# Layer 1 of a compressed interaction network: pairs of fields from four selected lists per block, and byte matrices cast by the transfers

## What was changed

Layer 1 takes four lists of fields per block instead of eight: each row holds four fields, and six chunks are the six pairs of lists. The rows are arranged so that each unordered pair of different fields occurs. Lists 0 to 2 are copied to SBUF by ScalarE; VectorE multiplies each with a later list in PSUM. The 39 squares, which these pairs do not hold, are computed from the input rows directly, split into head and rest, and mixed by two matmuls per block (head and rest of the squares with the head of the weights, then the squares' head with the rest of the weights). The byte matrices are an input of their own; four transfers from GpSimd's queue bring them from HBM and cast them to fp32r on the way. GpSimd clears the gap rows of the matrices before it issues them.

```diff
-RES_ROW = 32
-RES_TERMS = 3
-RES_PAIRS = F * (F + 1) // 2 - FULL * P
-RES_ROWS = (RES_TERMS - 1) * RES_ROW + RES_PAIRS
+SELECTS = 4
+FIXED = 3
+CYCLE = F - FIXED
+CHUNKS = [(0, 1), (0, 2), (1, 2), (0, 3), (1, 3), (2, 3)]
+FULL = len(CHUNKS)
 BW = N // 2
 NB = N // BW
 HEADS = 4
 HW = N // HEADS
 REST_ROW = 64
 ROWS_HL = REST_ROW + F
 ...
+AT_SQUARES = BW
+AT_SECOND = AT_SQUARES + M
+ROW_COLS = AT_SECOND + BW
+W0_PARTS = [(0, 1), (1, 2), (2, 4), (4, 6)]
 ...
-SHIFT_ORDER = [-1, 0, 1, 2, RES, 3, 4, 5]
-L1_ORDER = [0, 1, 2, 3, 4, RES, 5]
-SHIFTED = [(k, t) for k in range(NB) for t in SHIFT_ORDER]
-SHIFT_AT = {item: u for u, item in enumerate(SHIFTED)}
-AHEAD = 3
-TWO_SHIFTS = [(0, 0), (0, 5)]
-SEL_PARTS = [(-1, 0), (0, 1), (2, 4)]
-SEL_BY_DVE = (1, 2)
-SEL_BY_ACT = (4, PT)
-SYM_AFTER = [[], [0], [1, 2]]
-SPLIT = [(0, -1), (0, 0)]
-X_PARTS = [(0, AT_FIRST + BW), (AT_FIRST + BW, SEL + N)]
+SELECTED = [(k, i) for k in range(NB) for i in range(SELECTS)]
+SELECT_AT = {item: u for u, item in enumerate(SELECTED)}
+FIRST_SELECTS = [(0, 0), (0, 1), (0, 2)]
+SELECT_AFTER = {(0, 0): [(0, 3)], (0, 3): [(1, 0), (1, 1)], (0, 4): [(1, 2)], (0, 5): [(1, 3)]}
+SPLIT = [(0, 0), (0, 1)]
+SQUARES_AT = {(1, 3): 0, (1, 5): 1}
+SEL_PARTS = [(0, 2), (2, 4)]
+COPIES = [(0, 0, 0), (0, 0, 1), (0, 1, 0), (0, 1, 1), (0, 2), (1, 0), (1, 1), (1, 2)]
+COPY_AT = {item: u for u, item in enumerate(COPIES)}
+X_PARTS = [(0, BW), (BW, ROW_COLS)]
 X1L_AT = {(1, 1): 1}
 Y1_AT = {(2, 1): 1}
 ...
+def quadruples():
+
+    starts = [(F - FIXED, 0, 1, 5), (0, 2, 10, 17), (0, 3, 14, 23)]
+    rows = []
+    for i in range(CYCLE):
+        for block in starts:
+            rows.append([F - FIXED + i % FIXED if f >= CYCLE else (f + i) % CYCLE for f in block])
+    for g in range(CYCLE // 6):
+        six = [g + CYCLE // 6 * i for i in range(6)]
+        rows += [six[0:4], six[0:2] + six[4:6], six[2:6]]
+    fixed = list(range(CYCLE, F))
+    rows.append(fixed + fixed[:1])
+    rows += [[0] * SELECTS for _ in range(P - len(rows))]
+    return rows
+
 ...
-            def shift(k, t):
-
-                u = SHIFT_AT[k, t]
-                if (k, t) in SPLIT:
-                    pe.wait_ge(sel_ready, 2 * (SPLIT.index((k, t)) + 1))
+            def select_half(i, half):
+                at = slice(half * HW, (half + 1) * HW)
+                pe.matmul(split_bank[0, i][half][:, at], sel[:, i, :], xhl[:, at],
+                          start=True, stop=True).then_inc(select_full if half else half_full, 1)
+
+            def select(k, i):
+
+                if (k, i) in SPLIT:
+                    if i == 0:
+                        pe.wait_ge(sel_loaded[0], 2 * 16)
                     for half in range(2):
-                        at = slice(half * HW, (half + 1) * HW)
-                        if t < 0:
+                        if i == 0:
                             pe.wait_ge(rest_ready, half + 1)
-                        pe.matmul(split_bank(t, half)[:, at], sel[:, t + 1, :], xhl[:, at],
-                                  start=True, stop=True).then_inc(shift_full if half else half_full, 1)
+                        select_half(i, half)
                     return
-                if t < 0:
-                    pe.wait_ge(rest_ready, (k + 1) * HEADS // NB)
-                if k == 0 and t in [a for a, _ in SEL_PARTS]:
-                    pe.wait_ge(sel_ready, 2 * ([a for a, _ in SEL_PARTS].index(t) + 1))
-                if (k, t) == (0, SEL_BY_DVE[0]):
-                    pe.wait_ge(sel_dve_ready, 2)
-                if (k, t) == (0, RES):
-                    pe.wait_ge(sel_act_ready, 2)
-                if u >= len(shift_banks):
-                    was = SHIFTED[u - len(shift_banks)]
-                    if was[1] < 0:
-                        pe.wait_ge(base_ready, was[0] + 2)
-                    elif was[1] == RES:
-                        pe.wait_ge(res_ready, was[0] + 1)
-                    else:
-                        pe.wait_ge(z_ready, was[0] * FULL + was[1] + 1)
-                r = rows_of(max(t, 0))
-                pe.matmul(shift_bank(k, t)[0:r, :], sel[:, t + 1, 0:r], xhl[:, cols_of(k)],
-                          start=True, stop=True).then_inc(shift_full, 1)
+                if (k, i) == (0, SEL_PARTS[1][0]):
+                    pe.wait_ge(sel_loaded[1], 2 * 16)
+                if (k, i) == (1, 0):
+                    pe.wait_ge(rest_ready, HEADS)
+                if k:
+
+                    pe.wait_ge(rows_ready, [0, 1, 3, 4][i])
+                pe.matmul(select_bank[k, i][:, :], sel[:, i, :], xhl[:, cols_of(k)],
+                          start=True, stop=True).then_inc(select_full, 1)
+
+            def layer1_squares(k):
+
+                if k == 0:
+                    pe.wait_ge(w0sq_ready, 3)
+                pe.wait_ge(square_rest_ready, k + 1)
+                pe.matmul(l1out[k], w0sq[:, :], zsq[:, cols_of(k)], start=False, stop=False)
+                mm = pe.matmul(l1out[k], w0sq_rest[:, :], zsq[0:F, cols_of(k)], start=False, stop=(k == 0))
+                if k == 0:
+                    mm.then_inc(l1_done, 1)
 
             def layer1(k, t):
 
                 if k == 0 and t in [a for a, _ in W0_PARTS]:
                     pe.wait_ge(w0sym_ready, [a for a, _ in W0_PARTS].index(t) + 1)
-                if t == RES:
-                    if k == 0:
-                        pe.wait_ge(w0res_ready, 2)
-                    pe.wait_ge(res_ready, k + 1)
-                    pe.matmul(l1out[k], w0res[:, :], zres[:, cols_of(k)], start=False, stop=False)
-                    return
                 pe.wait_ge(z_ready, k * FULL + t + 1)
                 mm = pe.matmul(l1out[k], w0sym[:, t, :], z[:, t, cols_of(k)],
-                               start=(t == L1_ORDER[0]), stop=(t == L1_ORDER[-1]))
-                if t == L1_ORDER[-1]:
+                               start=(t == 0), stop=(k == 1 and t == FULL - 1))
+                if k == 1 and t == FULL - 1:
                     mm.then_inc(l1_done, 1)
 
 ...
-            for item in SHIFTED[:AHEAD]:
-                shift(*item)
+            for item in FIRST_SELECTS:
+                select(*item)
             keep_warm(vbank[2], WARM_GAP)
-            todo = SHIFTED[AHEAD:]
             for k in range(NB):
-                for t in L1_ORDER:
+                for t in range(FULL):
+                    if (k, t) in SQUARES_AT:
+                        layer1_squares(SQUARES_AT[k, t])
                     layer1(k, t)
-                    for _ in range(2 if (k, t) in TWO_SHIFTS else 1):
-                        if todo:
-                            shift(*todo.pop(0))
+                    for item in SELECT_AFTER.get((k, t), []):
+                        select(*item)
 ...
+            def copy_half(i, half):
 
                 at = slice(half * HW, (half + 1) * HW)
-                act.wait_ge(shift_full if half else half_full, 1)
-                act.activation(base[:, at], split_bank(-1, half)[:, at], ACT.Copy).then_inc(base_ready, 1)
-
-            def copy_base(k):
-                act.wait_ge(shift_full, SHIFT_AT[k, -1] + 1)
-                act.activation(base[:, cols_of(k)], shift_bank(k, -1)[:, :], ACT.Copy).then_inc(base_ready, 1)
-
-            def head_res(k):
-                act.wait_ge(res_full, k + 1)
-                act.activation(zres[:, cols_of(k)], shift_bank(k, RES)[0:RES_ROWS, :], ACT.Copy).then_inc(res_head_ready, 1)
+                if i and half:
+                    act.wait_ge(z_ready, 1)
+                elif i:
+                    act.wait_ge(half_z_ready, 1)
+                elif half:
+                    act.wait_ge(select_full, 1)
+                else:
+                    act.wait_ge(half_full, 1)
+                act.activation(rows[i][:, at], split_bank[0, i][half][:, at], ACT.Copy).then_inc(rows_ready, 1)
+
+            def copy_rows(k, i):
+
+                act.wait_ge(select_full, SELECT_AT[k, i] + 1)
+                if i:
+                    act.wait_ge(z_ready, k * FULL + [c for c, (_, b) in enumerate(CHUNKS) if b == i][-1] + 1)
+                act.activation(rows[i][:, cols_of(k)], select_bank[k, i][:, :], ACT.Copy).then_inc(rows_ready, 1)
+
+            def head_squares(k):
+                act.wait_ge(gap_ready, 3)
+                act.wait_ge(squares_ready, k + 1)
+                act.activation(zsq[0:F, cols_of(k)], squares[:, cols_of(k)], ACT.Copy).then_inc(square_head_ready, 1)
 
 ...
-            act.wait_ge(gap_ready, 2)
-            act.wait_ge(x_loaded[1], 16)
-            act.activation(sel_out(0, *SEL_BY_ACT), sel_in(*SEL_BY_ACT), ACT.Copy).then_inc(sel_act_ready, 1)
-            copy_half_base(0)
-            copy_half_base(1)
-            act.activation(sel_out(REST_ROW, *SEL_BY_ACT), sel_in(*SEL_BY_ACT), ACT.Copy).then_inc(sel_act_ready, 1)
+            copy_half(0, 0)
+            copy_half(0, 1)
+            copy_half(1, 0)
+            copy_half(1, 1)
             act.wait_ge(x_loaded[1], 16)
             head_x(2)
```

(210 more changed lines are left out.)

## What the kernel has to compute

```python
x0 = xk = inputs                      # (512, 39, 16)
for W in (f0, f1, f2):                # f0 (39*39, 128), f1 and f2 (128*39, 128)
    z = jnp.einsum('bfd,bgd->bfgd', x0, xk).reshape(b, f * g, d)
    cur = jnp.einsum('bpd,pm->bmd', z, W)
    outs.append(cur)
    xk = cur
return jnp.sum(jnp.concatenate(outs, axis=1), axis=-1)
```

## Where the time went without the edit

| | |
|---|---|
| median of 3 runs | 90.97 us (90.12 to 91.2) |
| the profiled execution | 89.83 us, its span 88.0 us |
| spans of the cores | 87.3 to 88.0 us, granted TensorE clock 1.00 on all |
| busy TensorE / VectorE / ScalarE / GpSimd | 83.7 / 68.5 / 52.6 / 65.0 us |
| chain that ended last | TensorE 81%, DMA 9% |
| DMA engines, share busy from 7 to 22 us | 0.98 to 1.00 |

### Profiler output for the unedited kernel

How to read it: one execution, slowest core, us unless ns; L and a number is a source line. 1 busy time by engine, 2 the same in 40 slices (tenths; PEclk the granted TensorE clock), 3 DMA queues, 4 the chain that set the end, 5 groups by cost and what they waited for, 6 DMA issues and landing times.

```text
span 88.0 us, 1663 instructions; the slowest of 8 cores (87.3 to 88.0 us)
## 1 busy us (share of the span) xinstructions
PE 83.7 (95%) x501; PEld 63.7 (72%) x501; DVE 68.5 (78%) x219; ACT 52.6 (60%) x164; POOL 65.0 (74%) x75
## 2 busy tenths in 40 slices
PE   5989989999999999999999999999999999999970
PEld 5955535435888887887888888788788788878660
DVE  4495756897388997997998698699599778899521
ACT  3682099590895597378287469647828748921310
POOL 1286989999968798779778968868995886896000
PEclk9999999999999999999999999999999999999999
DMA  1989999999998000000000000000000000000010
GB/s 29 176 197 281 274 296 325 301 305 328 339 332 296 37 0 0 0 0 15 4 0 0 7 0 0 0 0 0 4 0 0 0 0 0 0 4 7 0 30 7
DMA packets 3521, 7.91 MB, mean 90 GB/s; under 512 B 682, under 2 KB 1258, under 8 KB 3384
## 3 DMA queue, kind: packets, MB, share of 16 engines
q1 hardware_dynamic: 3460, 7.69, 29.8%
q10 hardware_dynamic: 52, 0.11, 0.4%
HBM read 7.70 MB, written 0.10 MB: 89 GB/s over the span
## 4 chain that ended last, share of the span: by engine, by line
PE 81%; DMA 9%; SPq 2%; DVE 2%; ACT 2%; issue 1%; DVEq 0%
PE vbank L363 9%; PE vbank L364 9%; PE vbank L365 9%; DMA w1raw<-w 9%; PE sbank L361 8%; PE sbank L360 8%; PE sbank L359 8%; PE Sbank L333 6%; PE Sbank L381 3%; PE vbank L361 3%; PE vbank L360 3%; PE vbank L359 3%; PE l1bank L400 3%; PE vbank L400 2%; SPq L269 2%; PE l1bank L381 1%
## 5 line engine op out<-in xcount | busy, mean ns | idle before, releaser
L618 DVE SCALAR_TENSOR_TENSOR acc<-vbank,xcol,acc 128x128 f32<-128x128 f32 x168 | 46.1, 342 | 6.4 <-PE vbank L365 5.9
L487 ACT ACTIVATE prod<-sbank,xcol 128x128 f32<-128x128 f32 x128 | 36.3, 370 | 16.7 <-PE sbank L361 16.3
L691 POOL TENSOR_TENSOR prod<-prod,prod 128x512 f32<-128x512 f32 x24 | 31.0, 1291 | 4.3 <-ACT prod L487 1.7
L363 PE MATMUL vbank<-w1h,x1l 128*128 128x512 f32 (+1 forms) x37 | 15.6, 421 | 0.0
L364 PE MATMUL vbank<-w1h,x1h 128*128 128x512 f32 (+1 forms) x37 | 14.1, 380 | 0.0
L365 PE MATMUL vbank<-w1l,x1h 128*128 128x512 f32 (+1 forms) x37 | 14.1, 380 | 0.0
L681 POOL TENSOR_TENSOR w1l<-w1raw,w1h 128x512 fp32r<-128x512 f32 (+1 forms) x10 | 12.2, 1255 | 0.1
L359 PE MATMUL sbank<-w1h,x1h 128*128 128x512 f32 x29 | 11.7, 404 | 0.0
L361 PE MATMUL sbank<-w1h,x1l 128*128 128x512 f32 x29 | 11.4, 393 | 0.0
L360 PE MATMUL sbank<-w1l,x1h 128*128 128x512 f32 x29 | 11.4, 392 | 0.0
L704 POOL TENSOR_TENSOR prod<-prod,acc 128x256 f32<-128x256 f32 x7 | 5.2, 736 | 4.9 <-DVE acc L618 4.9
(11 more groups left out here) (90 smaller groups left out, 113.6 us busy)
## 6 DMA issues: line engine op xcount, KB each, us to landing
w1raw<-w SPq DMA_DIRECT2D x9, 256.0 KB, 8.0
w2raw<-w SPq DMA_DIRECT2D x4, 512.0 KB, 14.7
xd<-xdiag SPq DMA_DIRECT2D x1, 1280.0 KB, 12.6
w2raw<-w SPq DMA_DIRECT2D x1, 448.0 KB, 16.1
w0pair<-w SPq DMA_DIRECT2D x1, 384.0 KB, 7.1
w0pair<-w SPq DMA_DIRECT2D x2, 128.0 KB, 4.0
w0pair<-w SPq DMA_DIRECT2D x1, 256.0 KB, 5.8
w1raw<-w SPq DMA_DIRECT2D x1, 192.0 KB, 8.4
```

Of the source, the lines that this page charges most:

```text
L363: pe.matmul(out, l, wh, start=True, stop=False)
L487: op = act.activation(out[:, e * M:(e + 1) * M], sbank[k % RING][:, e * M:(e + 1) * M], ACT.Copy, scale=xcol[:, j * F + f + e:j * F + f + ...
L618: op = dve.scalar_tensor_tensor(a, src, x, a, ALU.mult, ALU.add)
L691: pool.tensor_tensor(p[:, :], o[:, :], p[:, :], ALU.add).then_inc(adds_done[j], 1)
```

## Measured

The edit cost 5.8% of the run time.

The changed kernel takes 96.27 us (median of 4, 95.5 to 97.25) against 91.09 us before (median of 4; three of them are 90.12 to 91.2, the fourth 100.15): a ratio of 1.058 without that fourth one, with an interval of 1.045 to 1.071. On another chip it was 96.43 against 89.58 us, a ratio of 1.075 (1.067 to 1.084). It is slower.

What follows compares the result with a forecast made beforehand. The prediction took TensorE to bound layer 1: 2 us saved there, less 1.2 us lost to a later first product, gave 0.8 to 1 us gained. It expected 90.0 us, range 88.3 to 91.8.

Steps and rivals of the forecast that it cites:

- the landing times: Start of layer 1: first pair of byte transfers lands near 6.5 us, second near 8; first product near 8.2, 1.2 us lost.
- The prediction's way to the other side: Start: transfers land at 9 to 10 us, TensorE idles, clock falls to 1.2 GHz, about 93 us; slower by over 2% 0.18.
- The gain: Layer 1 on TensorE: fewer selections and half the waits, less the squares' added matmuls, together 2 us less.
- eight selections fewer: Layer 1 on TensorE: eight of 16 selections go, at 0.24 us each, 1.9 us less.
- TensorE sets the pace: Layer 1: TensorE hardly idles from 7.00 to 22.1 us and holds the chain, so time saved there goes to the end.
- The waits: Layer 1 on TensorE: some 1.2 us of the 15.1 us are waits, of which perhaps half stay.
- The squares' matmuls: Layer 1 on TensorE: the squares need four matmuls where the residue had two, 0.5 us more.
- GpSimd's later work: GpSimd after the start: moves ahead a little, so the rests of the weights stay ready before the scores need them.

## Afterwards

### Why the prediction was wrong

The forecast was 90.0 us, in a range from 88.3 to 91.8, and "slower by over 2%" had a chance of 0.18. The measured time is 96.27 us against 91.09.

**The main cause: the byte matrices land late, and TensorE stands behind them.** With these four transfers replaced by four casts on GpSimd, and the rest of the change kept (the cast kernel in what follows), the kernel took as long as the kernel before (ratio 1.001, interval 0.997 to 1.006), where the changed kernel has 1.058 and 1.075. Both sides of the ratio of 1.001 ran at a granted clock of 0.81 from about 12 us on, the changed kernel's at full clock. But most of the loss arises ahead of that point, and in the traces the cores of the cast kernel that kept the full clock span 86.8 to 89.2 us, against 92.0 to 95.4 of the changed kernel and 87.3 to 88.0 before. At full clock on all cores the cast kernel was not measured; an estimate from its long cores of 89.2 us is about 91 us, so the transfers account for some 5 of the 96.3 us.

**The step that failed: the landing times.** The prediction let each issue take GpSimd about 1 us, had the first pair land near 6.5 us and the second near 8, and the first product matmul start near 8.2 us. The issues were cheaper than that (0.71 us and three of 0.53, all done by 4.1 us), but from issue to landing it was 5.3 us, and up to 8.16 us for a single one. The third selection could start between 9.1 and 11.7 us and the first product between 10.4 and 13.0. The prediction had 4.0 us for small transfers in full queues before it, and still let the second pair land some 2.5 us after its own last issue (near 5.5 us by its 1 us each), and it asked for a typical core where the time is that of the slowest. So it put the first product 1.2 us later, where it came 3.4 to 6.0 us later than the 7.0 us before. With the other weights held back until they had landed, the four took 2.4 us and the third selection ran by 6.6 us. By the Trainium skill, "DMA: Bandwidth & Descriptors", section "Issuing engines are not separate DMA queues", the transfers of all issuing engines run on the same 16 DMA engines and interleave; the 5.3 against 2.4 us agree with it. The fixed part of about 2.0 us that the same page of the Trainium skill gives for a transfer from GpSimd, in its section "Anatomy of one DMA — SWDGE (gpsimd) path", is near the 2.4 us of the quiet queues.

**The clock: named, but left out of the sum.** The prediction's way to the other side was this one: transfers at 9 to 10 us, TensorE idle, the granted clock at the lower level for the first products, 93 us. The sum of 90 us has no term for it. The first products ran at the slow pace on every core, and it cost more than that. TensorE idled for 1.8 to 3.2 us ahead of the first selection and 0.6 to 3.0 us more ahead of the third; the granted clock of core 1 went from 1.00 to 0.50 (1.2 GHz) between 7 and 9 us and came back after 14 us; two passes of a product took 2.02 us rather than 1.10. With TensorE kept busy by more warming matmuls until the transfers landed, the kernel took 93.71 us (ratio 1.046, 1.040 to 1.052). So about 3.9 us of the loss are lateness, less the small gain of the new structure, and about 2.6 us, the difference of 96.3 to 93.7, are clock.

**The gain was sized too high, and VectorE was left out of it.** The prediction had 1.9 us from eight selections fewer, 0.5 us back for the squares (four matmuls where the residue had two), and 0.6 us from half of 1.2 us of waits: 2 us, all on the ground that TensorE sets the pace in layer 1. With the transfers' loss taken away, on a core at full clock, layer 1 took 13.17 us from the first product to the first score, where a typical core of the kernel before took 13.86 us: 0.7 us. With the transfers kept and TensorE kept busy until they landed it took 13.67 us: 0.2 us. Three terms were off.
- The waits were hardly there. On that core of the kernel before twelve products of 0.86 us, 13 selections of 0.24 us and two residue matmuls of about 0.24 us make 13.9 us, all of the stage. The prediction had taken 22.14 us, where the chain already stands on the second score matmul, as the stage's end, on a slower core; the first score matmul started there at 21.35 us, 14.35 us behind the first product, which leaves 0.4 us of waits even there. So there was little or nothing to regain.
- The squares' matmuls cost 0.8 us more than the residue's, not 0.5: per block 0.23 and 0.42 us on the chain, rather than 0.24 each. That leaves 1.9 - 0.8 = 1.1 us.
- The squares' work on VectorE was put at nothing. At full clock the chain leaves TensorE in the second half of layer 1 and stands on VectorE, on all eight cores of the changed kernel: its products and the two rests of the squares (39x512, both inputs in SBUF) follow each other, and TensorE waits. Of the 1.1 us it leaves 0.7 in the cast kernel and 0.2 with the longer warming; why these two differ is open. At a granted clock of 0.81 the chain stays on TensorE through this half, so the ratio of 1.001 doesn't show it. There, leaving the squares out gave back 2.0 us on TensorE and 1.5 us of time. At full clock they were never left out, so their full price is not measured.

Why the rests take from 0.68 to 1.57 us is in part open. They took 1.43 and 1.57 us on core 0 of the changed kernel, beside GpSimd's rests of w1. By the Trainium skill, "SBUF — State Buffer", section "Who interferes with whom", a VectorE instruction with two SBUF inputs contends with a GpSimd instruction that reads SBUF; the 1.4 to 1.6 us agree. But the first rest took 0.68 us on one core of the cast kernel, beside GpSimd's rests of w1 as well, so not each such pair collides.

**What held.** Eight selections did leave TensorE, and GpSimd's later work did not hold up the scores: no GpSimd instruction stands in the changed kernel's chain behind the four issues. That TensorE sets the pace held from the scores on, but not for the second half of layer 1.

### What to carry to other kernels

A small transfer ahead of the critical chain is priced by the queues that it lands in, not by its size: four transfers of 39 KB took 2.4 us from issue to landing in quiet queues and 5.3 us among weight packets, and a wait for several of them on eight cores takes the worst. Work that is done from bytes already in SBUF (0.4 to 0.5 us a cast here) should not be traded for such a transfer among the bulk. Making the bulk wait brought the transfers in early, but then w0 came late and the one execution at full clock took 91.72 us; issuing them ahead of the bulk was not tried. A wait that makes TensorE idle at the start is to be counted twice, as time and as clock: here 3.9 and 2.6 us.

Work that leaves the pacing engine pays only until the next engine sets the pace. Here 1.9 us of selections left TensorE and the squares came to VectorE, and VectorE's program took over in the second half of the stage. An estimate from rows of the changed kernel's core 1: twelve products at 0.69 us, 1.3 us for the squares and 3.0 us for their rests make 12.6 us of VectorE in the stage, against 12.8 us of TensorE (twelve products at 0.86, five selections at 0.24 and 1.3 us of squares). Two sums so near each other leave no engine free to wait for the other.

### What the runs showed of the hardware beyond that

- The granted clock of the records is not the whole truth at the start. Cores 0, 2 and 7 of the changed kernel have a mean of 0.997 or 0.998 and 1.00 in every stretch on core 0, but two passes of their first product took 2.02 us as on core 1, whose record shows 0.50. On them the 37 warming matmuls took 4.12 or 4.13 us, against 3.51 us on core 3.
- The cast kernel has this too: on two of four full-clock cores the first product's two passes took 2.02 us, and their scores began at 22.5 us instead of 20.2 to 20.5. No core of the kernel before showed it in its trace, though four of them also warmed for 4.13 us. By the spans it is rare there: 9 of 146 cores at full clock span 89.2 us or more, against 9 of 16 of the cast kernel at 89.0 or more. A start that is safe on seven cores is not yet safe on eight.
- The granted clock of 0.81 stands in traces of three chips. On most cores it is there from about 12 us to the end, on single pairs of cores (0 and 1, 2 and 3, and so on) only from 14 to 17 us. By their times it was there in all 19 runs of the cast kernel, in 6 of 13 with the longer warming, and in 21 of 28 of the kernel before beside them, but on the last of these chips in one of that kernel's eight only. No run here shows what brings it.
